# The last expert layer: tile results scattered by row numbers that travel with the tokens, and the weighted sums spread between the gated products

### What does this kernel compute?

```python
def _L1_ffn_ref(hidden_states, gate_w, expert_gate_up, expert_down, shared_gate_up, shared_down, shared_gate_vec):
    E, K, I, SI = (16, 4, 176, 704)
    def _silu_mul(gu, inter):
        return jax.nn.silu(gu[:, :inter]) * gu[:, inter:]
    x = hidden_states.reshape(-1, H)
    router_logits = x @ gate_w.T
    routing_probs = jax.nn.softmax(router_logits.astype(jnp.float32), axis=-1)
    topk_w, topk_idx = jax.lax.top_k(routing_probs, K)
    topk_w = topk_w / topk_w.sum(axis=-1, keepdims=True)
    combine = (jax.nn.one_hot(topk_idx, E, dtype=x.dtype) * topk_w[..., None]).sum(1)
    shared = _silu_mul(x @ shared_gate_up.T, SI) @ shared_down.T
    shared = shared * jax.nn.sigmoid(x @ shared_gate_vec.T)
    def step(acc, ew):
        w_gu, w_d, cw = ew
        h = _silu_mul(x @ w_gu.T, I)
        return (acc + h @ w_d.T * cw[:, None], None)
    sparse, _ = jax.lax.scan(step, acc0, (expert_gate_up, expert_down, combine.T))
    return (shared + sparse).reshape(orig_shape)
x = _layernorm(x + _L1_ffn_ref(x, ...), axis=-1)
```

### What was edited?

- Each token row carries one more number (257 instead of 256): ahead of each of the 4 rounds of the scatter GpSimd writes into that column where in `moe_out` the token's result of that choice belongs. It writes it for one half of the rows at a time, after the previous round's DMAs of that half have landed.
- In the tile loop VectorE turns the column of the loaded tile into an index (`max` with a spare place for padding slots), and the load of the tile two further on waits for that too. GpSimd stores each tile's results by an indirect DMA to these places, in the order of tokens, instead of SyncE's plain store. There are 4 result buffers instead of 2.
- Behind the tiles SyncE loads each row's 4 results by one plain DMA of 512 KB (10 buffers, in the room of the expert weights) instead of GpSimd's 64 gathers.
- The shared expert is computed for 10 rows ahead of the tiles instead of 8, and for 6 behind them.
- The weighted sums of a pair of rows are cut into 4 quarters (one choice of expert for both rows), and one quarter follows each gated product. What is left follows behind the last one.
- The normalised rows are written by ScalarE (`x * rstd - mean * rstd`, three activations a row) instead of VectorE.

The diff, cut to its core:

```diff
+XW = D + 1
+SPARE = TILES * P
...
-    FIRST = 8
+    FIRST = 10
     QROWS, NPAIR = 2, NB // 2
-    DEPTH = 4
-    X, ident = g["X"], g["ident"]
+    DEPTH, NYB, LAG = 10, 4, 3
+    X, XA, ident = g["X"], g["XA"], g["ident"]
...
-        xs, xTt, sl, h, hT, ysb = ([sb(f"{n}{u}", shape) for u in range(2)] for n, shape in (
-            ("xs", [P, D]), ("xTt", [P, KC, P]), ("sl", [P, FI]), ("h", [P, FI]), ("hT", [FH, 2, P]), ("ysb", [P, D])))
-        got = [sb(f"got{i}", [P, RK, D]) for i in range(DEPTH)]
+        xs, xTt, sl, h, hT = ([sb(f"{n}{u}", shape) for u in range(2)] for n, shape in (
+            ("xs", [P, XW]), ("xTt", [P, KC, P]), ("sl", [P, FI]), ("h", [P, FI]), ("hT", [FH, 2, P])))
+        ysb, place_u = [sb(f"ysb{i}", [P, D]) for i in range(NYB)], sb("place_u", [P, TILES], U32)
+        marks = sb("marks", [P, RK * NB + TILES])
+        place, spare = marks[:, 0:RK * NB].rearrange("p (k b) -> p k b", k=RK), marks[:, RK * NB:]
+        room = Room(weg.rearrange("p c e f -> p (c e f)"))
+        got = [room.take([P, RK, D]) for i in range(DEPTH)]
...
+        scattered = [sem(f"scattered{half}") for half in range(2)]
+        marks_in, marked, place_ready = sem("marks_in"), sem("marked"), sem("place_ready")
+        xs_in, y_stored = [sem(f"xs_in{u}") for u in range(2)], [sem(f"y_stored{i}") for i in range(NYB)]
...
             @block.sync
             def _(sp):
+                sp.dma_start(marks[:], marks_dram).then_inc(marks_in, 16)
                 w_ex.fetch(sp)
-                sp.wait_ge(scattered, 16 * RK * NB)
-
-                def load(j, u, has):
-                    k = 2 * j + u
-                    if has(0):
-                        if not isinstance(k, int) or k >= 2:
-                            sp.wait_ge(xT_done, k - 1)
-                        sp.dma_start(xs[u][:], xbuf[bass.ds(k * P, P), :]).then_inc(xs_in[u], 16)
-                    if has(-4):
-                        sp.wait_ge(y_read, k - 3)
-                        sp.dma_start(ybuf[bass.ds((k - 4) * P, P), :], ysb[u][:]).then_inc(y_stored[u], 16)
-
-                tile_periods(sp, load, 0, 4)
-                for b in range(NB):
+                for half in range(2):
+                    sp.wait_ge(scattered[half], 16 * RK * NB // 2)
+
+                def load(j, v, has):
+                    k, u = 4 * j + v, v % 2
+                    if not isinstance(k, int) or k >= 2:
+                        sp.wait_ge(xT_done, k - 1)
+                        sp.wait_ge(place_ready, k - 1)
+                    sp.dma_start(xs[u][:], xbuf[bass.ds(k * P, P), :]).then_inc(xs_in[u], 16)
+
+                def values(b):
+                    sp.dma_start(got[b % DEPTH][:], ybuf[SPARE + b * P * RK:SPARE + (b + 1) * P * RK, :].rearrange(
+                        "(p k) d -> p k d", k=RK)).then_inc(got_in[b % DEPTH], 16)
+
+                def store(b):
                     sp.wait_ge(x_out, b + 1)
                     sp.dma_start(out[b], X[:, b, :]).then_inc(stored, 16)
+
+                tile_periods(sp, load, 0, 0)
+                for i in range(NYB):
+                    sp.wait_ge(y_stored[i], 16 * ((TILES + NYB - 1 - i) // NYB))
+                for b in range(NB):
+                    if b >= DEPTH:
+                        sp.wait_ge(sums[b % 2], RK * ((b - DEPTH) // 2 + 1))
+                    values(b)
+                for b in range(NB):
+                    store(b)
                 sp.wait_ge(stored, 16 * NB)
...
-                def shared_rows(lo, hi):
+                def normalise(i):
+                    for b in (2 * i, 2 * i + 1):
+                        act.wait_ge(rstd_ready, b + 1)
+                        nc.scalar.activation(minus[:, b:b + 1], mv[:, b, 0:1], ACT.Copy, scale=-1.0).then_inc(shifted, 1)
+                        act.wait_ge(shifted, 2 * b + 1)
+                        nc.scalar.activation(shift[:, b:b + 1], minus[:, b:b + 1], ACT.Copy, scale=rstd[:, b:b + 1]).then_inc(shifted, 1)
+                        act.wait_ge(shifted, 2 * b + 2)
+                        nc.scalar.activation(X[:, b, :], acc[:, b, :], ACT.Identity, bias=shift[:, b:b + 1],
+                                             scale=rstd[:, b:b + 1]).then_inc(x_out, 1)
+
+                def shared_rows(lo, hi, back=False):
                     for r in range(lo, hi + 1):
                         for e in range(SE):
                             if r < hi:
                                 shared_silu(r, e)
                             if r > lo and e < 2:
                                 shared_in(r - 1, e)
-
-                def tile_period(j, u, has):
-                    k = 2 * j + u
+                            if back and e == 2 and r > lo + 1:
+                                normalise(r - lo - 2)
...
-                shared_rows(FIRST, NB)
+                shared_rows(FIRST, NB, back=True)
+                for i in range(NB - FIRST - 1, NPAIR):
+                    normalise(i)
...
+                    if has(1):
+                        dve.wait_ge(xs_in[1 - u], 16 * (2 * j + (v + 1) // 2 + 1))
+                        nc.vector.tensor_tensor(place_u[:, bass.ds(k + 1, 1)], xs[1 - u][:, D:XW], spare[:, bass.ds(k + 1, 1)],
+                                                ALU.max).then_inc(place_ready, 1)
                     if has(-1):
                         dve.wait_ge(y_done, k)
-                        if has(-3):
-                            dve.wait_ge(y_stored[1 - u], 16 * (j + (u - 1) // 2))
-                        nc.vector.tensor_copy(ysb[1 - u][:], ps_y[1 - u]).then_inc(y_read, 1)
+                        if has(-5):
+                            dve.wait_ge(y_stored[(v - 1) % NYB], 16 * (j + (v - 1) // NYB))
+                        nc.vector.tensor_copy(ysb[(v - 1) % NYB][:], ps_y[1 - u]).then_inc(y_read, 1)
...
+                def weighted(i, k):
+
                     for u in range(2):
                         b = 2 * i + u
-                        dve.wait_ge(got_in[b % DEPTH], 16 * RK * (b // DEPTH + 1))
-                    for k in range(RK):
-                        for u in range(2):
-                            b = 2 * i + u
-                            if k:
-                                dve.wait_ge(sums[u], RK * i + k)
-                            nc.vector.scalar_tensor_tensor(acc[:, b, :], got[b % DEPTH][:, k, :], wk[:, b, k:k + 1], acc[:, b, :],
-                                                           ALU.mult, ALU.add).then_inc(sums[u], 1)
+                        if k == 0:
+                            dve.wait_ge(acc_ready, 2 * i + 2)
+                            dve.wait_ge(got_in[b % DEPTH], 16 * (b // DEPTH + 1))
+                        else:
+                            dve.wait_ge(sums[u], RK * i + k)
+                        nc.vector.scalar_tensor_tensor(acc[:, b, :], got[b % DEPTH][:, k, :], wk[:, b, k:k + 1], acc[:, b, :],
+                                                       ALU.mult, ALU.add).then_inc(sums[u], 1)
+
...
-                tile_periods(dve, tile_period, 0, 1)
+                tile_periods(dve, tile_period, 1, 1)
                 for r in range(FIRST, NB):
                     for e in range(SE):
                         shared_hidden(r, e)
-                    if r > FIRST:
-                        accumulate(r - 1)
-                        combine(r - FIRST - 1)
-                        if r > FIRST + 1:
-                            normalise(r - FIRST - 2)
-                accumulate(NB - 1)
-                combine(NPAIR - 1)
-                normalise(NPAIR - 2)
-                normalise(NPAIR - 1)
+                        if e == 0 and r > FIRST + 1:
+                            accumulate(r - 2)
+                        n = SE * (r - FIRST) + e - LAG
+                        if n >= 0:
+                            weighted(n // RK, n % RK)
+                            if n % RK == RK - 1:
+                                statistics(n // RK)
+                accumulate(NB - 2)
+                for n in range(SE * (NB - FIRST) - LAG, RK * NPAIR):
+                    if n == RK * (NPAIR - 1):
+                        accumulate(NB - 1)
+                    weighted(n // RK, n % RK)
+                    if n % RK == RK - 1:
+                        statistics(n // RK)
                 cb.end()
 
             @block.gpsimd
             def _(pool):
                 pool.wait_ge(slots_ready, 1)
                 pool.wait_ge(zeroed.sem, zeroed.total)
+                pool.wait_ge(marks_in, 16)
                 for k in range(RK):
-                    for b in range(NB):
-                        nc.gpsimd.indirect_dma_start(xbuf, bass.IndirectOffsetOnAxis(ap=slot_u[:, k, b:b + 1], axis=0),
-                                                     X[:, b, :], None).then_inc(scattered, 16)
-
-                def gather(b):
-                    if b >= DEPTH:
-                        pool.wait_ge(sums[b % 2], RK * ((b - DEPTH) // 2 + 1))
-                    for k in range(RK):
```

(103 more changed lines are left out.)

### What does the profiler show before the change?

One profiled execution on the slowest core, in us unless ns is written; L12 is line 12 of the kernel. 1 busy time (PEld: TensorE's weight loads), 2 busy tenths in 40 slices (PEclk: granted clock), 3 DMA queues, 4 the chain that ended last, 5 costly groups with the idle time before them and its releaser, 6 DMA issues. The chain is left out here.

```text
span 2042.2 us, 29827 instructions
## 1 busy us (share of the span) xinstructions
PE 1653.7 (81%) x8294; PEld 1092.3 (53%) x8294; DVE 1185.5 (58%) x2772; ACT 882.0 (43%) x2794; POOL 675.0 (33%) x662
## 2 busy tenths in 40 slices
PE   4878789644556488879999999999998787999965
PEld 3555544432333366646666666666665654777743
DVE  2888658678887455546666566665665321333255
ACT  3665610141441378735555455555455222333311
POOL 0333256124227210143434344434342075000174
PEclk9988889576877699979999999999999788999988
DMA  3111710010222000200000000000010522333332
GB/s 104 42 39 39 304 52 0 1 50 28 68 78 75 29 13 10 114 13 7 7 5 5 5 8 8 5 5 5 8 47 0 170 94 96 104 104 104 93 105 81
DMA packets 68154, 108.53 MB, mean 53 GB/s; under 512 B 9723, under 2 KB 55323, under 8 KB 67355
## 3 DMA queue, kind: packets, MB, share of 16 engines
q1 hardware_dynamic: 58371, 83.23, 12.2%
q0 software_dynamic: 8704, 23.08, 3.6%
q10 hardware_dynamic: 1008, 1.31, 0.2%
HBM read 59.99 MB, written 41.31 MB: 50 GB/s over the span
## 5 line engine op out<-in xcount | busy, mean ns | idle before, releaser
L1594 ACT ACTIVATE x_prob<-x_s,x_nb,x_rs 128x256 f32<-128x256 f32 x256 | 142.5, 562 | 183.5 <-DVE x_nb L1703 183.2
L510 ACT ACTIVATE a_prob<-a_ps_s,a_nmax 128x128 f32<-128x128 f32 x512 | 180.9, 399 | 17.9 <-DVE a_nmax L601 17.9
L2203 POOL DMA_INDIRECT m_got<-moe_out,m_slot_u x64 | 61.5, 961 | 237.6 <-DMA moe_out<-m_ysb 210.9
L1504 PE MATMUL x_s<-x_kT,x_qT 128*128 128x256 f32 x512 | 134.4, 386 | 0.0
L1761 POOL TENSOR_TENSOR xT<-x_own,x_other 128x512 f32<-128x512 f32 x64 | 81.0, 1265 | 161.2 <-DVE x_other L1646 136.1
L1522 PE MATMUL x_o<-x_pT,x_v 128*128 128x512 f32 x256 | 123.4, 605 | 6.3 <-ACT x_pT L1602 6.3
L1453 PE MATMUL x_F<-w_x_wq,x_xT 128*128 128x512 f32 x256 | 121.9, 599 | 7.1 <-ACT x_kT L1585 7.1
L1928 PE MATMUL m_bank<-mxq,xT 128*128 128x352 f32 x256 | 97.4, 512 | 31.6 <-DVE m_hs L2121 31.1
L510 ACT ACTIVATION_READ_ACCUMULATOR a_prob<-a_ps_s,a_nmax 128x1 f32 x512 | 122.3, 239 | 0.0
L1530 PE MATMUL x_p<-w_x_wo,xT 128*128 128x256 f32 x512 | 113.2, 379 | 0.0
L2135 DVE TENSOR_TENSOR m_h<-m_bank,m_sl 128x176 f32<-128x176 f32 x79 | 27.0, 342 | 142.5 <-ACT m_sl L2081 142.5
(11 more groups left out here) (320 smaller groups left out, 4018.2 us busy)
## 6 DMA issues: line engine op xcount, KB each, us to landing
moe_in<-zero SPq DMA_DIRECT2D x20, 512.0 KB, 13.9
m_xs<-moe_in SPq DMA_DIRECT2D x79, 128.0 KB, 2.0
moe_out<-m_ysb SPq DMA_DIRECT2D x79, 128.0 KB, 1.7
a_wv<-in_L_ffn_mxw SPq DMA_DIRECT2D x12, 512.0 KB, 3.7
w_ex_gu<-in_L_ffn_expert_gu SPq DMA_DIRECT2D x1, 5632.0 KB
mx_out<-mx_ysb SPq DMA_DIRECT2D x10, 512.0 KB, 3.2
a_xs<-X SPq DMA_DIRECT2D x32, 128.0 KB, 2.9
w_ex_down<-in_L_ffn_expert_down SPq DMA_DIRECT2D x1, 2816.0 KB
```

The lines of the kernel that those rows point to most:

```text
L510: m = nc.scalar.activation(prob[:, h, :], ps_s[:, bank, at, :], ACT.Exp, bias=nmax[:, bank, at:at + 1], accum_out=sums[u][:, h:h + 1])
L1504: m = nc.tensor.matmul(ps_s[i % 2][:, e, :], qT[u][:, h // REP, h % REP, :], kT[u][:, h // REP].rearrange("p t s -> p (t s)"), start=True, ...
L1594: m = nc.scalar.activation(prob[i % 2][:, e, :], ps_s[i % 2][:, e, :], ACT.Exp, bias=nb[:, h:h + 1], scale=rs[u][:, h:h + 1], accum_out=su ...
```

### What were the times without the change?

| what | before |
|---|---|
| time, median of 3 runs | 2048.04 us (2047.46 to 2048.21) |
| time of the profiled execution | 2044.33 us |
| span of the profiled execution | 2042.2 us |
| PE busy | 1653.7 us (81%) |
| DVE busy | 1185.5 us (58%) |
| ACT busy | 882.0 us (43%) |
| POOL busy | 675.0 us (33%) |
| mean granted TensorE clock | 0.904 |
| last stage: scatter by POOL | 1636.6 to 1718 us |
| last stage: 79 tiles | 1722 to 1927 us |
| last stage: behind the tiles | 1927 to 2042 us |

### What was expected?

The prediction took waits, not work, to bound the kernel behind the tiles, with PE also idle 14.2 us ahead of them. Its terms, +6 +7 -38 = -25 us, gave 2023 us, range 2009 to 2038.

### Did it help?

New time over old: 0.9833, so faster.

| | before | changed |
|---|---|---|
| time, median | 2047.75 us (2047.15 to 2048.21, 4 runs) | 2012.79 us (2007.00 to 2019.43, 4 runs) |
| ratio to before | | 0.9833, 95% interval 0.9812 to 0.9853 |
| span of the profiled execution | 2042.2 us | 2009.2 us |
| first tile's transposes on PE | 1721.9 us | 1725.4 us |
| first shared product behind the tiles | 1927.2 us | 1937.0 us |

The kernel became 1.7% faster. Up to 1600 us the two traces agree in every busy time to about 2 us. The 33.0 us by which the span fell are all in the last stage: the tiles start 3.5 us later, their loop takes 6.3 us longer, and what follows them takes 42.8 us less (3.5 + 6.3 - 42.8 = -33.0).

The account below looks back on a forecast made before the run.

Parts of the forecast that it names:

- the start of the tiles (+6 us): Ahead of the tiles: eight column writes make the scatter end later, so the tiles start about 6 us later.
- the tile loop (+7 us): In the tile loop: the load waits for VectorE's index and turns just critical, 7 us for 79 tiles.
- the stretch behind the tiles (-38 us): From the last tile to the end: 77 us in place of 115, with two rows fewer left there.
- Waits and not work bound the kernel behind the tiles: Behind the tiles, kernel before: VectorE's block waits for GpSimd's gathers; PE stands still until 1961.7, 115 us to the end.
- The six rows with the wait for the first values: Behind the tiles: first row 6 us, wait for last scatter and first loads 4 us, five rows at 9 us.
- The remaining sums and statistics: Behind the last row: 11 quarters at 0.81 us, three pairs' statistics at 1.8 us, two shared sums, about 15 us.
- eight column writes of 0.75 us: Ahead of the tiles: GpSimd's column writes, estimated from 1.12 us for two small operations, delay the scatter's end 6 us.
- a small loss of 0.09 us on every tile: In the tile loop: load there at about 1856.1 to 1856.3, PE takes the tile at 1856.17; 0.09 us a tile.
- The way to a slower kernel that I named: Load ring in the tile loop: later issue and 1028-byte rows bring tiles from 2.55 to 3.0 us, losing 36 us.

### Why was the prediction right, and where its terms were off?

The forecast was 2023 us, 25 us less than before; the kernel took 2012.79 us, 35 us less. Of the forecast's three terms, the start of the tiles (+6 us) came to +3.5 us, the tile loop (+7 us) to +6.3 us and the stretch behind the tiles (-38 us) to -42.8 us.

The main cause: the 115.0 us behind the tiles became 72.2 us because two limits that stood side by side went together, and because two of the eight rows there were moved ahead of the tiles. GpSimd's 64 gathers at 1.25 us could only start when all tiles were stored. And VectorE's block of eight sums and two statistics held PE's next row up: PE waited 3.3 us ahead of each of the last four rows, and its own work in the row took 10.3 us instead of 8.4 us, because the clock was granted at its lower level, 1.2 GHz, for a part of it after the wait. Together that made a row 13.7 us instead of 8.4 us. The longest single wait, of 6.9 us up to 1961.72 us, was for two deviations that GpSimd formed only behind 24 of its gathers. The wait in the kernel before, then a row before and a row of the changed kernel (us, busy us of PE, PEld, DVE, ACT and POOL, granted clock, DMA share, GB/s):

```profile
1989.33 2.42 PE L1928 MATMUL m_bank<-mxq,xT 128*128 128x352 f32 x4 [3.32 <-DVE m_hs L2121]
...
1975.68:1989.33 13.65, 10.33 (x34) 6.71 (x34) 7.02 (x22) 2.17 (x7) 8.76 (x11) 0.87 0.33 96
...
1959.68:1968.07 8.39, 8.39 (x36) 5.70 (x35) 6.26 (x21) 4.15 (x13) 1.10 (x2) 1.00 0.35 110
```

Taking one limit away is worth less while the other stands. Behind the tiles, with ten rows ahead of them, the four combinations took:

| | sums in blocks | sums woven |
|---|---|---|
| gathers behind the tiles | 108.1 us | 104.5 us |
| scatter per tile, plain loads | 92.4 us | 72.2 us |

(The first of the four is the kernel before with ten rows ahead, so it also has VectorE's normalised rows and four value buffers; giving VectorE its rows back in the changed kernel was measured alone and costs 1.9 us.) Weaving is worth 3.6 us while the gathers stand and 20.2 us without them; the scatter per tile is worth 15.7 us with blocks and 32.3 us with the weaving. The two rows moved ahead show the same: in the kernel before they cut the stretch by 6.9 us (115.0 to 108.1 us), in the changed one by 15.0 us (87.2 to 72.2 us, there with the quarters starting five gated products earlier too). All these lengths are of one execution of each kernel.

Point by point:

- "Waits and not work bound the kernel behind the tiles": right, with one part left out. From its first to its last product there PE stood still for 23.2 of 100.9 us before, and for 1.3 of 52.1 us now. But its work was slower too: 77.7 us for eight rows (9.7 us each) before, 50.8 us for six rows (8.5 us each) now, because after the waits the clock was granted lower. Of the 42.8 us, less waiting brought about 21.9 us, two rows fewer 16.9 us and the clock 9.9 us, and what follows PE's last product took 6.0 us more (14.1 to 20.1 us).
- The stretch behind the tiles was forecast at 77 us and took 72.2 us. The six rows with the wait for the first values were counted at 55 us and took 48.3 us (1937.0 to 1985.3 us). The first two took 14.2 us where 19 were counted: PE stood still for 0.83 us and not for 4, since VectorE takes the first quarter only behind the fourth gated product and PE has other work in hand. The others were counted at 9 us and took 8.4 us, as they do ahead of the tiles (the chain has the same product at 1954.52 and 1962.91 us). The remaining sums and statistics took 15.1 us where 15 were counted, and from there to the end it was 8.8 us where 7 were.
- The start of the tiles was forecast 6 us later, by eight column writes of 0.75 us that hold up the scatter, and came 3.5 us later. The size of a write was wrong: for 128x8 numbers the first took 1.37 us and the other seven 0.21 us each, and the last of the 64 scatters started 1.8 us later than before (1719.1 against 1717.3 us). So was the path: not the scatter but the last shared sum of the ten rows now released PE, after 1.18 us of idle time, while the first tile's load was issued at 1721.7 us, 3.7 us ahead of PE's start.
- The tile loop was forecast 7 us longer, by a small loss of 0.09 us on every tile, and took 6.3 us longer. That the load had lost its slack was right; a loss spread over every tile was wrong, and that the sum came out near is partly luck. The load is issued right behind the index (index at 1810.81, load at 1811.09 us), lands 2.1 us later as a rule, and PE wants it 2.2 us after its issue: a load of 3.69 us costs 1.48 us on PE. The tiles without a late load took 2.54 us, 0.03 us more than the same tiles with four token buffers, and single late loads stopped PE for 6.0 us in all. In the kernel before the load went out ahead of the gated product (1852.54 against 1853.42 us) instead of behind it and the index, and even its slowest, of 3.3 us, stopped PE nowhere in the loop. With four token buffers the loop took 201.8 us, so the late loads cost more than the 6.3 us; against them stands a gain that I had not counted. The changed loop takes four tiles a round instead of two: with plain stores and ten rows ahead such a loop took 203.3 us, and one of two tiles a round 205.0 us. How many loads are late enough differs, and so does the loss: the same loop took 211.6, 216.6, 216.7 and 220.5 us in four profiled executions, and 203.3 to 205.3 us in the three with plain stores. The median time therefore holds a part that differs from run to run. The late loads fall together with a transfer of instructions each time (last section).
- The way to a slower kernel that I named, a tile of 3.0 us, did not come about; the worst loop that was measured is 220.5 us, 2.8 us a tile, and was outweighed by the gain behind the tiles (that kernel still ran 13.7 us under its 2046.78 us of before).
- ScalarE's normalised rows were not put into the sum as a gain, and are a small one: 1.9 us.

### What carries over to other kernels?

When two engines each come close to setting a stretch, count both ends and not only the one that the chain of waits names: here weaving alone shows 3.6 us, and it is worth 20.2 us once the gathers are gone. Count a wait of PE with what follows it: a wait of 3.3 us in a row cost 5.3 us, since the row's work ran at a lower granted clock. Work that must follow a barrier on a slow issuer (64 gathers) could here be turned round into work inside the loop ahead of it (79 scatters), because the address travels with the data. And a new condition on a prefetch is paid in lost slack, first by the rare slow transfer: look at the largest landing time, not at the median, when choosing the number of buffers.

### What did the hardware show that I had not expected?

- Loads of one 128 KB tile landed in 2.0 to 2.1 us in the median and in up to 3.2 to 4.1 us at worst, in each of the eight kernels profiled: 3.2 to 3.4 us in the three with plain stores and 3.7 to 4.1 us in the five with scatters beside the loads. In the changed kernel the six on which PE waited lay 21 to 22 us apart, and beside each of them the DMA queues show one packet of 16 KB in the instruction queue (q8); so do they beside the nine loads of 3.0 to 3.9 us on which PE waited in the kernel with the sums in blocks. For the load at 1811.19 us this is the view of the DMA queues (queue, kind: packets, MB, share of 16 engines), from 1811.1 to 1815 us:

```profile
q1 hardware_dynamic: 201, 0.19, 19.4%
q0 software_dynamic: 86, 0.22, 16.3%
q8 instruction: 1, 0.02, 2.3%
```

  The share of 2.3% of 16 engines in 3.9 us is 1.4 us of one engine, about what the load is late by (3.69 against 2.1 us). So I take it that an instruction packet holds up one DMA engine and with it that engine's part of the load. Over all eight kernels 99 of the 632 loads had such a packet under way beside them. All 51 loads of 3.0 us or more are among these 99; the other 48 landed sooner, and the slowest of the 533 without a packet took 2.8 us. That is coincidence and not shown by an experiment: no run moved or removed the instruction packets, and three more of them between 1740 and 1808 us of the changed kernel stopped PE nowhere. The kernel before has ten such packets in its loop and enough slack. The Trainium skill, page "Runtime: NRT & Kernel Launch", section "Instruction fetch mechanics", says that instructions are refilled in blocks of 16 KiB by a DMA queue of the sequencer, at a cost "mostly hidden". The traces agree on the size for the packets of q8; the cost, if it is theirs, is hidden in the kernel before and not in the changed one.
- GpSimd's indirect scatter of a 128 KB tile took 0.96 us to issue and landed after 2.4 us (2.4 to 3.1 us), beside a busy VectorE, and every one of the 79 did. The Trainium skill, page "DMA: Bandwidth & Descriptors", section "Anatomy of one DMA — SWDGE (gpsimd) path", fits 2.0 us plus the bytes over 436 GB/s, an estimate of 2.3 us for 128 KB. The trace agrees to 0.1 us.
- ScalarE's activation with a scale and a bias from SBUF took 0.60 us on 128x256, where its plain copy of 128x256 out of PSUM took 0.37 us and VectorE's operation for the same row 0.46 us.
- A 512 KB load of values landed 7.4 us after its issue in the median with ten of them in flight, and 3.5 us at best; the stretch averaged 150 GB/s.
